# The fourth expert pair in rounded parts, the gates' chain one pair later

## The edit

Pair 3 leaves WHOLE: its layer two is done in six float32r matmuls instead of two float32 ones, with a second gelu on ScalarE and a remainder on VectorE. On ScalarE keep(0) moves behind gelu(4), take2(1) moves ahead of gelu(4), and the copy of the turned gates moves behind gelu(6). On VectorE split(3) and low2(1) stand ahead of the end of the gates' arithmetic and split(4) in the middle of it. On TensorE the gates' transpose moves from after second(3) to after second(4), right before turn2(2).

```diff
--- before.py
+++ after.py
@@ -84,7 +84,7 @@
 V_ROWS = (0, BR, POOL // 2)
 
 
-WHOLE = (0, 1, 2, 3)
+WHOLE = (0, 1, 2)
 KEPT = 4
 
 
@@ -557,16 +557,16 @@
                 if owner2(k) == 1:
                     normalise(k, x2t, normed2)
             gelu(3)
-            keep(0)
             act.wait_ge(gs_done, 1)
             act.activation(gth[:, :], gs[:, :], ACT.Tanh, scale=0.5).then_inc(tanh_done, 1)
+            take2(1)
             gelu(4)
+            keep(0)
             keep(1)
-            take2(1)
             gelu(5)
+            gelu(6)
             act.wait_ge(gate_turned, 1)
             act.activation(gate_t[:, :], bank(7, NT * E, BPX), ACT.Copy).then_inc(gate_copied, 1)
-            gelu(6)
             keep(2)
             take2(2)
             gelu(7)
@@ -854,12 +854,22 @@
             need(n)
             n = mark(dve.tensor_reduce(grank[:, :], g4, AX.X, ALU.add))
 
+            def split(n):
+                if n in WHOLE:
+                    return
+                dve.wait_ge(gelu_done, n + 1)
+                dve.tensor_tensor(pair_of(h_lo, n), pair_of(hf, n), pair_of(h_hi, n).bitcast(F32),
+                                  ALU.subtract).then_inc(h_split, 1)
+
+            split(3)
+            low2(1)
             dve.wait_ge(tanh_done, 1)
             n = mark(dve.tensor_scalar(gden[:, :], gth[:, :], -1.0, 1.0, ALU.mult, ALU.add))
             mark(dve.tensor_scalar(gnum[:, :], gth[:, :], 1.0, None, ALU.add))
             need(n)
             need(mark(dve.reciprocal(gden[:, :], gden[:, :])))
             need(mark(dve.tensor_tensor(gex[:, :], gnum[:, :], gden[:, :], ALU.mult)))
+            split(4)
             mark(dve.tensor_reduce(gm[:, :], by_tile(gex), AX.X, ALU.add))
             need(mark(dve.scalar_tensor_tensor(gate[:, :], grank[:, :], 2.0, gex[:, :], ALU.is_lt, ALU.mult)))
             need(mark(dve.tensor_reduce(gsum[:, 0:NT], by_tile(gate), AX.X, ALU.add)))
@@ -871,13 +881,6 @@
             def add_residual(c):
                 p = pr[:, c * BPX:c * BPX + BLOCKS[c]].unsqueeze(1).broadcast_to([C, PH, BLOCKS[c]])
                 dve.tensor_tensor(block_of(xs, c), block_of(xs, c), p, ALU.add).then_inc(acc[c], 1)
-
-            def split(n):
-                if n in WHOLE:
-                    return
-                dve.wait_ge(gelu_done, n + 1)
-                dve.tensor_tensor(pair_of(h_lo, n), pair_of(hf, n), pair_of(h_hi, n).bitcast(F32),
-                                  ALU.subtract).then_inc(h_split, 1)
 
             def last_splits(n):
                 for j in range(2):
@@ -906,8 +909,6 @@
                 dve.wait_ge(acc[c], e + 1)
                 dve.tensor_tensor(block_of(xs, c), block_of(xs, c), phases(slot(g), c), ALU.add).then_inc(acc[c], 1)
 
-            low2(1)
-            split(4)
             split(5)
             dve.wait_ge(x_in, 16)
             dve.wait_ge(xg_done, 1)
@@ -1199,7 +1200,7 @@
                     second(n - LAG)
                 if n == 4:
                     turn2(1)
-                if n == 5:
+                if n == 6:
                     pe.wait_ge(gate_done, 1)
                     pe.transpose(bank(7, NT * E, BPX), gate[:, :], ident[0:BPX, 0:BPX]).then_inc(gate_turned, 1)
                 if n == 6:
```

## The computation

```python
def _L0_ffn_ref(x, gate_w, gate_b, w1, b1, w2, b2):   # x: layer-normed tokens, 2304 x 96
    scores = jnp.einsum('bsd,de->bse', x, gate_w) + gate_b
    probs = jax.nn.softmax(scores, axis=-1)
    topk_vals, topk_idx = jax.lax.top_k(probs, TOP_K)          # 2 of 4 experts
    mask = jnp.sum(jax.nn.one_hot(topk_idx, NUM_EXPERTS), axis=-2)
    masked = probs * mask
    masked = masked / (jnp.sum(masked, axis=-1, keepdims=True) + 1e-09)
    h = gelu(jnp.einsum('bsd,edh->ebsh', x, w1) + b1)          # 96 -> 384, exact gelu
    y = jnp.einsum('ebsh,ehd->ebsd', h, w2) + b2               # 384 -> 96
    return jnp.einsum('bse,ebsd->bsd', masked, y)
...
x = x + conv_attention(_ln_c(x))      # the first 45 us of the kernel, not touched
t = _to_tokens(x)
t = t + _L0_ffn_ref(_ln_t(t), ...)
```

## Baseline

| | before |
|---|---|
| three executions | 131.06, 131.36, 131.53 us |
| profiled execution | 131.59 us, its span 129.5 us |
| PE busy | 123.8 us, 96% |
| DVE busy | 108.6 us, 84% |
| ACT busy | 82.3 us, 64% |
| busy PE, 48 to 62 us | 14.00 of 14.00 us |
| busy PE, 62 to 86 us | 23.87 of 24.00 us |
| granted TensorE clock | 1.0 in every stretch |

### Its profile

How to read it: one execution, slowest core, us unless ns; L and a number is a source line. 1 busy time by engine, 2 the same in 40 slices (tenths; PEclk the granted TensorE clock), 3 DMA queues, 4 the chain that set the end, 5 groups by cost and what they waited for, 6 DMA issues and landing times.

```text
span 129.5 us, 1950 instructions
## 1 busy us (share of the span) xinstructions
PE 123.8 (96%) x648; PEld 91.4 (71%) x648; DVE 108.6 (84%) x284; ACT 82.3 (64%) x127; POOL 31.3 (24%) x50
## 2 busy tenths in 40 slices
PE   6999999999999999999999999999999999999980
PEld 2335744667997786566887878877778877889950
DVE  5779879999599989999778599999977959696992
ACT  1535769955764157399696777755777577767810
POOL 8669449992009200370000000000000000000000
PEclk9999999999999999999999999999999999999999
DMA  4999900000000000000266999004000010001001
GB/s 115 282 265 218 198 5 0 0 0 0 5 3 0 0 0 3 0 0 0 53 192 178 244 254 235 0 0 117 2 0 0 0 57 0 5 0 57 3 0 57
DMA packets 4233, 8.24 MB, mean 64 GB/s; under 512 B 1950, under 2 KB 3310, under 8 KB 4128
## 3 DMA queue, kind: packets, MB, share of 16 engines
q1 hardware_dynamic: 3822, 7.68, 23.6%
q10 hardware_dynamic: 402, 0.45, 1.3%
HBM read 7.17 MB, written 0.96 MB: 63 GB/s over the span
## 4 chain that ended last, share of the span: by engine, by line
PE 90%; DVE 5%; ACT 2%; issue 1%; DVEq 0%
PE psum L965 17%; PE psum L969 17%; PE psum L966 17%; PE psum L1019 9%; PE psum L997 7%; PE psum L1187 5%; PE psum L1009 3%; PE psum L953 3%; PE psum L985 2%; PE psum L961 2%; PE psum L978 2%; PE psum L1117 2%; DVE qkc L897 1%; DVE vc L726 1%; DVE xs L907 1%
## 5 line engine op out<-in xcount | busy, mean ns | idle before, releaser
L879 DVE TENSOR_TENSOR h_lo<-hf,h_hi 128x960 fp32r<-128x960 f32 (+1 forms) x25 | 27.8, 1116 | 9.3 <-ACT hf L532 8.3
L531 ACT ACTIVATE h_hi<-psum 128x960 fp32r<-128x960 f32 (+1 forms) x25 | 23.5, 940 | 17.0 <-PE psum L969 17.0
L532 ACT ACTIVATE hf<-psum 128x960 f32<-128x960 f32 (+1 forms) x29 | 27.2, 937 | 2.0 <-PE psum L969 2.0
L965 PE MATMUL psum<-xn_hi,w_hi 97*128 97x480 f32 (+1 forms) x60 | 23.6, 394 | 0.0
L969 PE MATMUL psum<-xn_lo,w_hi 97*128 97x480 f32 (+1 forms) x60 | 22.4, 373 | 0.0
L966 PE MATMUL psum<-xn_hi,w_lo 97*128 97x480 f32 (+1 forms) x60 | 22.3, 372 | 0.0
L965 PE MATMUL psum<-h_hi,w_hi 128*96 128x480 f32 (+1 forms) x52 | 19.4, 373 | 0.1
L966 PE MATMUL psum<-h_hi,w_lo 128*96 128x480 f32 (+1 forms) x52 | 19.2, 369 | 0.0
L969 PE MATMUL psum<-h_lo,w_hi 128*96 128x480 f32 (+1 forms) x52 | 19.2, 368 | 0.0
L965 PEld LDWEIGHTS psum<-xn_hi,w_hi 97*128 97x128 f32 x60 | 11.3, 188 | 2.6 <-issue 0.5
L1019 PE MATMUL psum<-xn,pars 97*96 97x480 f32 (+1 forms) x30 | 12.6, 555 | 0.3 <-ACT xn L408 0.3
(11 more groups left out here) (160 smaller groups left out, 186.3 us busy)
## 6 DMA issues: line engine op xcount, KB each, us to landing
gb<-gates SPq DMA_DIRECT2D x4, 720.0 KB, 6.2
xs<-x SPq DMA_DIRECT2D x1, 900.0 KB, 7.3
out<-xs SPq DMA_DIRECT2D x5, 180.0 KB, 2.0
xn<-gates SPq DMA_DIRECT2D x1, 720.0 KB, 12.2
w1s<-w SPq DMA_DIRECT2D x1, 576.0 KB
w2s<-w SPq DMA_DIRECT2D x1, 576.0 KB, 10.5
xte<-xt SPq DMA_DIRECT2D x2, 270.0 KB, 5.4
xte<-xt SPq DMA_DIRECT2D x2, 180.0 KB, 3.1
```

The lines of the kernel that those rows point to most:

```text
L531: act.activation(pair_of(h_hi, n), src, ACT.Gelu)
L532: act.activation(pair_of(hf, n), src, ACT.Gelu).then_inc(gelu_done, 1)
L879: dve.tensor_tensor(pair_of(h_lo, n), pair_of(hf, n), pair_of(h_hi, n).bitcast(F32), ALU.subtract).then_inc(h_split, 1)
L965: pe.matmul(o, w_h, m_h, start=start, stop=False)
```

## Forecast, written ahead of the run

From 46 us on TensorE was taken to set the pace, with no later idle time to catch up. The kernel before, 131.36 us, plus 2.3 us of delay (the fourth pair's 1.4 included) gave 133.7 us, range 132.6 to 134.9.

## Measured

The edit cost 2.5% of the run time.

The changed kernel took 134.31 us (median of four executions, 133.86 to 135.71), the kernel before 131.22 us beside it (131.06 to 131.53). The ratio is 1.0251 with a 95% interval of 1.0173 to 1.0329: about 3.1 us slower.

The account below looks back on a forecast made before the run.

Parts of the forecast that it names:

- The fourth pair waits for the copy-out: TensorE, fourth pair's layer two: starts about 61.4 us, not 59.66, behind expert 0's copy-out; 1.75 us lost.
- The rounded parts save 0.3 us on TensorE: Fourth pair's layer two: six rounded matmuls (1.29 us) replace two float32 ones (1.61 us), so TensorE gains 0.3 us.
- The turn of block 2 waits for the gates' copy behind gelu 6: TensorE, turn2(2): starts near 66.3 us instead of 63.99, 2.3 us late in all, the fourth pair's 1.4 included.
- VectorE has 3 us to spare, so a late broadcast adds little: VectorE near 77 us: gates' broadcast some 4.5 us later, about 3 us before TensorE needs remainders, so little added.
- The way to the other side: Both copies come before TensorE needs them, leaving the 0.3 us saved and shorter turn: 131.0 us; chance of faster 0.03.

## Review

### Why the prediction was right, and where its sum was short

The forecast was 133.7 us, in a range of 132.6 to 134.9, slower with a chance of 0.93; the kernel took 134.31 us against 131.22, 3.1 us slower where 2.3 were forecast. The main cause of the outcome is the order of ScalarE's list: the copy-out of expert 0 placed behind a take that waits for TensorE and behind a gelu. With that copy-out alone put back the kernel took 132.55 us, over half of the loss won back; with the moves alone, and the fourth pair's layer two left as it was, it took 134.37 us, the whole loss. In the profiled executions, counted from the turn of block 0 (the first step of the expert stage, at 44.43 us after the change and 44.93 before), the loss is 3.30 us. Putting the copy-out back takes 1.69 us off it, and putting the gates' copy back ahead of gelu 6 as well takes off 0.89 more. Issuing the broadcast of block 1's gates at once takes 0.78 us off the changed kernel; this one shows in the trace alone, as the medians (134.01 against 134.31 us) are too close to tell. The same holds for the 0.89 us (132.53 against 132.55 us). All times below are compared from that turn, which adds 0.5 us to a time of the changed kernel.

- **The fourth pair waits for the copy-out.** The forecast let the pair's layer two start at about 61.4 us in place of 59.66, as it begins expert 2 in the bank that expert 0 still holds. It started at 61.02, so at 61.52 on the forecast's clock, 1.86 us late where 1.75 was forecast, after a wait of 1.70 us for the copy-out. Right in mechanism and nearly in size. The Trainium skill, "TensorE: Matmul & The Clock Gate", section "Architectural detail: the array is 16× 32×32, not 1× 128×128", says that ScalarE's and VectorE's queues are strict FIFO. The trace agrees: ScalarE stood idle for 0.98 us ahead of the take while the copy-out, which needed only sums long finished, stood two entries behind.
- **The rounded parts save 0.3 us on TensorE.** Two float32 matmuls of 480 columns took 1.61 us of issue (59.66 to 61.27 before the change), six rounded ones 1.36 us in the changed kernel (61.02 to 62.38, with the restart after the wait in it) and 1.30 in the pair behind it. Right as a size. Whether it reached the end is not shown: with the moves alone TensorE was 0.3 us later at block 2's turn (66.23 against 65.93), but level by 84.5 us, as the two gates broadcasts happened to take 9.60 us in that execution and 9.99 in the changed kernel's. By the Trainium skill, "FP8 and Floating Point Precision", section "TensorE Precision Notes", true FP32 takes four passes through the array; eight passes in 1.61 us is 0.20 us each, beside 0.22 for a rounded one, which agrees.
- **The turn of block 2 waits for the gates' copy behind gelu 6.** Forecast near 66.3 us in place of 63.99; measured 65.93 plus the 0.5, so 66.43, with 0.67 us of waiting. Right, with a small slip in the sum: gelu 6, at 62.90 before and 1.45 us later by the forecast's own steps, had to start at 64.35 and not 64.2, and it started at 64.39. The two waits are not independent: with the first one removed the second grew from 0.67 to 1.13 us, because TensorE came 1.88 us sooner to a copy that came 1.45 us sooner.
- **VectorE has 3 us to spare, so a late broadcast adds little: this step failed.** The forecast saw that the gates would leave some 4.5 us later, and they did (copied at 65.61 instead of 61.58, plus 0.5). It put VectorE's slack at about 3 us, up to the remainders that TensorE needs. But from 80 to 92 us VectorE is busy 11.90 of 12 us in the kernel before, as up to 85.5 us it still gates block 0's kept experts beside block 1's. There the remainder for the pair at 82.18 us ends at 81.53, 0.65 us ahead, and the gating multiply that frees the bank for the pair at 85.09 ends at 84.95, 0.14 us ahead, which is no more than TensorE takes to start after a wait (87.75 to 87.89 in the changed kernel). So the slack was 0.5 us at the first of these pairs and nothing at the second. VectorE waited 0.75 us for block 1's broadcast, which put it 0.83 us further behind than TensorE (3.30 against 2.47 us), and it passed that on whole: TensorE's lag behind the kernel before grew from 2.47 to 2.80 us at the remainder and to 3.30 at the gating multiply. With block 1's broadcast issued at once behind block 0's, TensorE's lag stayed near 2.45 us. This 0.8 us is most of what the forecast was short of.
- **The way to the other side**, 131.0 us if both copies came in time, was sound in kind and optimistic in size: with both copies put back, and the broadcasts issued sooner too, the kernel took 131.68 us, ratio 1.0025 (0.9984 to 1.0067). TensorE still waited 0.35 us for the gates' copy there.

What the rounded parts cost without the moves was seen too, with only their remainder ahead of the end of the gates' arithmetic: 131.84 us, ratio 1.0055 (1.0014 to 1.0096), as TensorE then waits 0.54 us for gates that VectorE ends later.

### What to carry to other kernels

Before an entry of an in-order engine is moved behind another, ask what frees a buffer for the busiest engine: a 0.65 us copy-out that ran in idle time cost 1.7 us once it stood behind a wait and a gelu. Slack has to be read where it is smallest up to the point at which the engine catches up, not at the next consumer: here an engine that was 99% busy for 12 us handed a late start of 0.83 us on whole. A saving of 0.3 us can be hidden by a transfer: the two broadcasts on the chain differed by 0.4 us between two executions.

### What the runs showed of the hardware

The broadcast of one block's gates (720 KB) took 5.04 us when issued alone, and the next one, issued with three more behind it, was there after 4.95 us; so block 1's was there 10.0 us after block 0's was issued. In the run with both copies put back and all broadcasts issued behind one another, block 1's was there 8.1 us after block 0's was issued (67.08 to 75.20). So the queue's wait between the first two cost about 1.9 us by these two traces, and it saved nothing here: block 0's gates are first used after block 1's (78.08 against 77.45 us in the changed kernel).

The same transfer did not always take the same time. The broadcast of block 0's gates, issued alone, took 5.04 us in the changed kernel, 4.86 with the moves alone and 4.71 with both copies put back; the gates' write to memory took 1.5 us in those three and 2.85 us in one other run.

The identical first 45 us of the eight kernels ended between 44.22 and 44.95 us. That is as much as one of the effects studied, so the traces were compared from a common event.
